# Conditioned quantized FFN: TensorE started on unused products, weight loads held back, and the rounding of x moved to VectorE

**Profiler page.** The page is one execution under the profiler, slowest core; times in us unless marked ns, Lnnn a source line. Parts: engine busy times, 40 slices in busy tenths (PEclk is TensorE's granted clock), DMA queues, the critical chain, the costliest instruction groups (busy, mean ns, idle before and its releaser), DMA issues.

```text
span 94.2 us, 1224 instructions; the slowest of 8 cores (92.8 to 94.2 us)
## 1 busy us (share of the span) xinstructions
PE 84.3 (89%) x354; PEld 65.7 (70%) x354; DVE 72.3 (77%) x147; ACT 62.6 (66%) x98; POOL 40.5 (43%) x51
## 2 busy tenths in 40 slices
PE   0059899999999999999999999999999999999930
PEld 0047587878888778788786787878778887768810
DVE  0440497767669897999899998999999777799670
ACT  0440725527587888879879697987978778688200
POOL 1087106000000219876937478484765808248000
PEclk9999999999999999999999999999999999999995
DMA  1899999629799200000000000000000000000084
GB/s 32 241 182 279 302 302 268 204 60 159 202 221 244 59 0 0 0 0 0 0 3 0 7 0 0 0 0 0 0 0 0 3 0 7 0 0 3 0 303 142
DMA packets 4855, 7.60 MB, mean 81 GB/s; under 512 B 1040, under 2 KB 2544, under 8 KB 4848
## 3 DMA queue, kind: packets, MB, share of 16 engines
q1 hardware_dynamic: 3664, 5.35, 22.6%
q10 hardware_dynamic: 864, 1.12, 4.5%
q0 software_dynamic: 320, 1.05, 3.5%
HBM read 6.46 MB, written 1.05 MB: 80 GB/s over the span
## 4 chain that ended last, share of the span: by engine, by line
PE 84%; DMA 8%; SPq 1%; ACT 1%; DVEq 1%; issue 1%; DVE 0%
PE psum L895 23%; PE psum L898 22%; PE psum L920 11%; PE psum L912 11%; PE psum L831 9%; DMA x_in<-xT 8%; PE psum L864 4%; PE psum L873 4%; PE psum L845 1%; DVEq L100 1%; ACT x_hi L420 1%; ACT wc_hi L424 1%; SPq L288 0%; SPq L287 0%; SPq L285 0%
## 5 line engine op out<-in xcount | busy, mean ns | idle before, releaser
L895 PE MATMUL psum<-y_hi,gu_w 128*128 128x512 f32 (+1 forms) x88 | 35.8, 407 | 0.0
L898 PE MATMUL psum<-y_lo,gu_w 128*128 128x512 f32 (+1 forms) x88 | 34.8, 395 | 0.0
L691 DVE TENSOR_SCALAR psum<-psum,ratios 128x512 f32<-128x512 f32 (+1 forms) x31 | 22.9, 756 | 3.0 <-PE psum L898 2.7
L455 ACT ACTIVATE psum<-psum,ratios 128x512 f32<-128x512 f32 (+1 forms) x33 | 21.4, 667 | 3.7 <-PE psum L898 3.6
L474 ACT ACTIVATE psum<-psum,ratios 128x512 f32<-128x512 f32 x34 | 20.5, 661 | 2.5 <-PE psum L920 2.5
L895 PEld LDWEIGHTS psum<-y_hi,gu_w 128*128 128x128 f32 (+1 forms) x88 | 16.3, 186 | 6.5 <-ACT psum L455 1.2
L898 PEld LDWEIGHTS psum<-y_lo,gu_w 128*128 128x128 f32 (+1 forms) x88 | 16.4, 186 | 3.5
L344 POOL TENSOR_SCALAR d_w<-d_sum 128x512 fp32r<-128x512 uint8 (+1 forms) x11 | 6.9, 630 | 24.0 <-DVE d_sum L645 23.8
L920 PE MATMUL psum<-x_lo,d_w 128*128 128x512 f32 (+1 forms) x44 | 17.2, 395 | 0.0
L912 PE MATMUL psum<-x_hi,d_w 128*128 128x512 f32 (+1 forms) x44 | 17.2, 395 | 0.0
L366 POOL TENSOR_TENSOR x_lo<-h_in,x_hi 128x512 fp32r<-128x512 f32 x10 | 12.9, 1294 | 0.8
(11 more groups left out here) (59 smaller groups left out, 91.9 us busy)
## 6 DMA issues: line engine op xcount, KB each, us to landing
x_in<-xT SPq DMA_DIRECT2D x4, 256.0 KB, 2.7
wc_in<-wcT ACTq DMA_DIRECT2D x4, 256.0 KB, 7.8
q_gu_sb<-q_gu SPq DMA_DIRECT2D x4, 192.0 KB, 8.7
outT<-x_in SPq DMA_DIRECT2D x3, 256.0 KB, 2.4
q_gu_sb<-q_gu SPq DMA_DIRECT2D x2, 304.0 KB, 6.4
q_d_sb<-q_d SPq DMA_DIRECT2D x2, 224.0 KB, 5.5
zw_gu<-z_gu SPq DMA_DIRECT2D x1, 256.0 KB, 13.8
outT<-x_in SPq DMA_DIRECT2D x2, 128.0 KB, 2.5
```

The costliest lines, as they stand in the source:

```text
L455: act.activation(gu_ps[0:n, bank, :], gu_ps[0:n, bank, :], ACT.Copy, scale=r_gu[0:n, m, 0, g:g + 1]).then_inc(gu_passed[bank], 1)
L691: dve.tensor_scalar(gu_ps[0:n, bank, :], gu_ps[0:n, bank, :], r_gu[0:n, m, 1, g:g + 1], None, ALU.mult).then_inc(gu_passed[bank], 1)
L895: pe.matmul(out, w, y_hi[:, g, :], start=(g == 0), stop=False, skip_group_check=(g > 0))
L898: pe.matmul(out, w, y_lo[:, g, :], start=False, stop=True, skip_group_check=(g > 0)).then_inc(gu_filled[bank], 1)
```

**Old kernel.**

- time, median of 3 (us): 96.33 (96.09 to 96.51)
- profiled execution: time, span (us): 96.4, 94.2
- spans of the 8 cores (us): 92.8 to 94.2
- mean granted TensorE clock by core: 0.990 to 1.000
- PE busy: 84.3 us, 89%
- VectorE busy: 72.3 us, 77%
- ScalarE busy: 62.6 us, 66%
- GpSimd busy: 40.5 us, 43%
- chain that ended last: PE 84%, DMA 8%, all others 1% or less each
- moved by DMA: 7.60 MB

**Computes.**

```python
def cond(x, adapter_mapping, W, b, lora_As, lora_Bs):          # 512 -> 512
    base_out = jnp.einsum('bti,oi->bto', x, W) + b
    A = lora_As[adapter_mapping]                               # rank 16, 32 slots
    Bm = lora_Bs[adapter_mapping]
    lora_h = jnp.einsum('bti,bir->btr', x, A)
    return base_out + jnp.einsum('btr,bro->bto', lora_h, Bm) * 2.0

def ffn(y, qweight_gu, qzeros_gu, scales_gu, qweight_down, qzeros_down, scales_down):
    w_gu = dequant(...)       # 4 bit: scale[g] * (w - (zero[g] + 1)), groups of 128 rows, 512 x 2752
    inter = jnp.einsum('bsh,hf->bsf', y, w_gu)
    gate, up = inter[..., :1376], inter[..., 1376:]
    h = jax.nn.silu(gate) * up
    w_d = dequant(...)        # 1376 x 512
    return jnp.einsum('bsf,fh->bsh', h, w_d)

out = x + ffn(cond(x, ...), ...)      # x is (128, 32, 512), float32
```

**Change tried.** Five products of a constant tile, whose result nobody reads, run on TensorE ahead of the first real ones; GpSimd sets the tile. SyncE waits until the last quarters of x and of the dense weights have landed before it issues the first quantized words and zeros, and it issues the column constants after x's second quarter instead of its first. VectorE rounds all four quarters of x, and ScalarE only the weights.

```diff
--- before.py
+++ after.py
@@ -180,12 +180,12 @@
         q_gu_loaded = [sem(f"q_gu_loaded{i}") for i in range(3)]
         q_d_loaded = [sem(f"q_d_loaded{i}") for i in range(3)]
 
-        warm_step, dve_step = sem("warm_step"), sem("dve_step")
+        warm_step, dve_step, gate_set = sem("warm_step"), sem("dve_step"), sem("gate_set")
         rows_made, odd_made, odd_filled, odd_taken = (sem("rows_made"), sem("odd_made"), sem("odd_filled"),
                                                       sem("odd_taken"))
         inverse_made, ratios_made, squares_made = sem("inverse_made"), sem("ratios_made"), sem("squares_made")
         x_hi_made, x_lo_made, wc_hi_made = sem("x_hi_made"), sem("x_lo_made"), sem("wc_hi_made")
-        wc_lo_made, first_x_hi_made = sem("wc_lo_made"), sem("first_x_hi_made")
+        wc_lo_made = sem("wc_lo_made")
         a_turned, a_made = sem("a_turned"), sem("a_made")
         ranks_filled, ranks_made = sem("ranks_filled"), sem("ranks_made")
         cond_filled, y_hi_made, y_lo_made = sem("cond_filled"), sem("y_hi_made"), sem("y_lo_made")
@@ -221,9 +221,6 @@
         def gu_made_of(m):
             return (first_gu_made, m + 1) if m < PREPARED else (gu_made, m + 1 - PREPARED)
 
-        def x_hi_of(k):
-            return (x_hi_made, k) if k else (first_x_hi_made, 1)
-
         def gu_bank(m, half):
             return m % 2 * 2 + half
 
@@ -285,7 +282,10 @@
                 sp.dma_start(x_in[:, k, :], xT[k * P:(k + 1) * P, :]).then_inc(x_loaded[k], 16)
                 if k == 0:
                     sp.dma_start(ints_sb[:], ints).then_inc(ints_loaded, 16)
+                if k == 1:
                     sp.dma_start(columns_sb[:], columns).then_inc(columns_loaded, 16)
+            sp.wait_ge(x_loaded[KT - 1], 16)
+            sp.wait_ge(wc_loaded[KT - 1], 16)
             load_z_gu(0)
             load_q_gu(0, range(0, EARLY))
             load_z_d(0)
@@ -309,6 +309,7 @@
         @block.gpsimd
         def _(pool):
             pool.memset(warm[:], 0.0).then_inc(warm_step, 1)
+            pool.memset(gate[:, 0, 0:LN], 1.0).then_inc(gate_set, 1)
 
             def gather(out, table, rows_of, loaded):
                 pool.indirect_dma_start(out, None, table, bass.IndirectOffsetOnAxis(ap=rows_of, axis=0)
@@ -415,10 +416,6 @@
             act.wait_ge(warm_step, 1)
             act.activation(warm[:], warm[:], ACT.Silu).then_inc(warm_step, 1)
 
-            def x_high(k):
-                act.wait_ge(x_loaded[k], 16)
-                act.activation(x_hi[:, k, :], x_in[:, k, :], ACT.Copy).then_inc(x_hi_made, 1)
-
             def w_high(k):
                 act.wait_ge(wc_loaded[k], 16)
                 act.activation(wc_hi[:, k, :], wc_in[:, k, :], ACT.Copy).then_inc(wc_hi_made, 1)
@@ -427,9 +424,7 @@
                 act.wait_ge(a_turned, g + 1)
                 act.activation(a_sb[:, g, :], gu_ps[:, g, :], ACT.Copy).then_inc(a_made, 1)
 
-            w_high(0)
-            for k in range(1, KT):
-                x_high(k)
+            for k in range(KT):
                 w_high(k)
             def first_weights(m):
                 act.wait_ge(gu_summed, m + 1)
@@ -532,12 +527,12 @@
                 instruction.then_inc(dve_step, 1)
                 dve.wait_ge(dve_step, steps[0])
 
-            def first_x_high():
-                dve.wait_ge(x_loaded[0], 16)
-                dve.tensor_copy(x_hi[:, 0, :], x_in[:, 0, :]).then_inc(first_x_hi_made, 1)
+            def x_high(k):
+                dve.wait_ge(x_loaded[k], 16)
+                dve.tensor_copy(x_hi[:, k, :], x_in[:, k, :]).then_inc(x_hi_made, 1)
 
             def x_low(k):
-                dve.wait_ge(*x_hi_of(k))
+                dve.wait_ge(x_hi_made, k + 1)
                 dve.tensor_tensor(x_lo[:, k, :], x_in[:, k, :], x_hi[:, k, :].bitcast(F32),
                                   ALU.subtract).then_inc(x_lo_made, 1)
 
@@ -653,14 +648,17 @@
                                   rank_mask.unsqueeze(2).to_broadcast([P, LB, T]), ALU.mult
                                   ).then_inc(ranks_made, 1)
 
-            first_x_high()
+            x_high(0)
             adapter_rows()
             for k in range(3):
+                if k >= 1:
+                    x_high(k)
                 x_low(k)
                 if k == 2:
                     check_groups()
                     invert_scales()
                 w_low(k)
+            x_high(3)
             x_low(3)
             count_odd()
             w_low(3)
@@ -832,11 +830,11 @@
                               start=(k == 0 and w is wc_hi and v is x_hi), stop=False)
 
             def cond_high(k):
-                cond_part(k, wc_hi, x_hi, (wc_hi_made, k + 1), x_hi_of(k))
+                cond_part(k, wc_hi, x_hi, (wc_hi_made, k + 1), (x_hi_made, k + 1))
                 cond_part(k, wc_hi, x_lo, (wc_hi_made, k + 1), (x_lo_made, k + 1))
 
             def cond_low(k):
-                cond_part(k, wc_lo, x_hi, (wc_lo_made, k + 1), x_hi_of(k))
+                cond_part(k, wc_lo, x_hi, (wc_lo_made, k + 1), (x_hi_made, k + 1))
 
             def turn_adapters(g):
                 pe.wait_ge(a_loaded[g], 16)
@@ -844,6 +842,10 @@
                     part = slice(k * P, (k + 1) * P)
                     mm = pe.transpose(gu_ps[:, g, part], a_rows[:, g, part], ident[:])
                 mm.then_inc(a_turned, 1)
+
+            pe.wait_ge(gate_set, 1)
+            for _ in range(5):
+                pe.matmul(gu_ps[:, 0, 0:LN], gate[:, 0, 0:P], gate[:, 0, 0:LN], start=True, stop=True)
 
             cond_high(0)
             cond_low(0)
```

**Estimate beforehand.** The prediction took TensorE waiting for data, opening with x's second quarter, as the bound. Starting that quarter at 8.8 instead of 11.2 us saves 2.4 us, less 0.2 us for short waits: 94.1 us, range 93.1 to 95.7 us.

**Effect.** The edit saved 0.7% of the run time.

The changed kernel takes 95.56 us (95.41 to 95.74), against 96.35 us (96.09 to 96.51) for the one before: a ratio of 0.993, 95% interval 0.9903 to 0.9957. It is faster by 0.8 us where 2.2 us had been forecast. Run once more on another chip it gave a ratio of 0.998 (0.9949 to 1.0015), so the size of this gain is not settled; the intervals of the two hardly overlap.

The account below looks back on a forecast made before the run.

Parts of the forecast that it names:

- Which path bound the start: Opening of the kernel: TensorE waits for x's second quarter, landing at 9.99 us, and starts it at 11.22 us.
- If they bring the clock up: Unused products ahead of the first quarter: its twelve products then need 2.9 us and end near 8.7 us.
- the 2.4 us: Saving at the start of TensorE's second quarter, forecast to move from 11.2 to 8.8 us.
- The start of the second quarter: On TensorE, near 8.8 us: data at 7.5 to 8.5 us with held loads, plus one 0.63 us rounding.
- As TensorE is saturated behind, nearly all of it should reach the end: After the second quarter TensorE runs back to back, so nearly all of the 2.4 us saved shortens the total time.
- new short waits: Allowance of 0.2 us taken off the 2.4 us saved, for waits newly appearing after the change.
- strongest way to the other side: Held quantized words reach VectorE at 24.2 us, masked ranks wait, time about 100 us; slower was given 0.07.

**Why the prediction was wrong: on two cores there was no lead, and on six it ran into VectorE's way behind the quantized words.**

The time was forecast to fall by 2.2 us and fell by 0.8 us. The main cause of the measured outcome: the change took one path away and a second one lay about 1 us behind it. That second path goes from the first quantized words through VectorE's queue, worked off in order, to y's low parts, and takes 6.0 us. On the six cores where the clock rose in time, TensorE's second quarter started 2.0 us earlier in the mean, and y's low part only 0.9 us. The path is shown to bind by lengthening it alone, by 1.2 us of extra operations: the median span of the changed kernel's cores went from 93.35 to 94.45 us (on another chip; the kernel before has 93.6 and 93.7 us on the two) and its time from 96.2 to between 98.1 and 98.2 us, while the kernel before stayed where it was (ratio 1.001, 0.998 to 1.004). A second cause stands beside it in the traced execution: on two cores the clock did not rise in time, and the slowest core of all, 93.6 us, is one of them; the slowest on the VectorE path has 93.4 us.

- **Which path bound the start: right for the traced core, too simple for the chip.** The prediction took the late second quarter of x as the opening limit. On core 5, the one in the page, it was. On five of the eight cores the slow first quarter ran straight into the second with no wait listed, and on a sixth with 0.06 us, so the low clock itself was the limit there.
- **"If they bring the clock up": held on six of eight cores; counting the gain on all was a step that failed.** On cores 0 and 1 of the trace after, the unused products ended at 5.78 us, TensorE stood idle for 0.74 and 0.51 us until the first weights were rounded, and the real products still went at 0.43 us. Their second quarter started at 10.99 and 11.04 us, and they ended at 93.4 and 93.6 us. The forecast named the condition, then counted the 2.4 us as if it held on each core. The slowest of eight needs it on all. This was not needed for the loss, as a second trace of the same kernel, on another chip, had the clock up on every core by the fifth real product and took 96.05 us. The Trainium skill, "TensorE: Matmul & The Clock Gate", Part 1, says that "the default state is throttled, and activity releases the throttle", and gives 426.7 ns from start to start for 512 columns at the lower level; the traces' 0.43 us agree. It adds that the moment of the rise varies from run to run, by 0.5 us either way; here the products were fast at 5.7 us on some cores and only near 10 us on others, with the unused ones starting at 1.14 us on all, so the spread was wider.
- **The start of the second quarter: right where the clock rose, but partly for another reason.** Forecast near 8.8 us; 8.5 to 9.4 us on six cores. The prediction had the held loads make room for it, and said that without them the second quarter would still come at 11.2 us. With the hold taken out of the changed kernel it started at 9.1 to 9.8 us on six cores. So the hold was not what brought it; the column constants, moved behind x's second quarter, are the likely reason and were not moved alone. That the number came out is in part luck.
- **"As TensorE is saturated behind, nearly all of it should reach the end": this step failed.** A saturated engine shows that nothing else was later, not by how much the next one was early. The number could be read from the trace before. The words were first used at 19.62 us there, VectorE's way behind them takes 6.0 us, so 25.6 us; y's low part started at 26.28 us, and on the way VectorE had waited for TensorE's ranks (the adapters' products):

```profile
26.28 1.53 DVE L684 SCALAR_TENSOR_TENSOR y_lo<-psum,columns_sb,y_hi 128x512 fp32r<-128x512 f32 x2 [1.04 <-ACT y_hi L448]
...
DVE ranks L651 <- PE psum L864: 0.5, 1, 0.5
```

  The slack was 0.7 us on that core, the slowest, and 0.4 to 2.3 us on all eight. Of 2.4 us saved on TensorE only this much could pass, unless the words came earlier. The 0.2 us taken off for "new short waits" was the mis-sized term: it measured 1.1 us on the six cores with the clock up (2.0 us less 0.9 us).
- **The hold does not bring the words earlier.** They were used at 18.2 to 19.6 us before and at 18.2 to 20.0 us after. The prediction's strongest way to the other side had this mechanism with the wrong size: it put their arrival at 24.2 us and the time at 100 us. Issued behind x and the weights they took 4.4 us instead of 8.7 us, and the mechanism took part of the gain instead of reversing it. A third possibility, a gain capped by the words at their old time, was missing among the outcomes.
- **Neither part is shown to work alone, and the best time came with both limits moved.** Without the unused products the ratio was 1.000 (0.9974 to 1.0031); with seven of them instead of five and the full hold 1.000 (0.9956 to 1.0039); with seven and the words released one quarter earlier 0.987 (0.98 to 0.9939), 95.1 us. What the rounding of x on VectorE is worth was not run alone. Nor is it settled why the first five executions were better (0.993) than those on the second chip (0.998); in the second trace the last weights were rounded 1.0 us later in the mean and the words, which are held behind them, used 0.7 us later.

**What to carry to other kernels.**

Before counting a saving on a saturated engine, follow the next path that joins it (here: words landed, plus the in-order work of VectorE, against the start of the operation where both meet) and cap the gain at that slack, core by core. When a transfer is held back to speed up another, write down when its data are used now and when they would be, as both the gain and the cost are there. When the benefit is a state that has to be reached on every core, forecast the slowest of them, not the one in the page.

**What the runs showed of the hardware.**

TensorE's clock does not answer to activity ahead of time in a fixed way. Ten recorded passes back to back, from 1.14 to 5.78 us, left cores 0 and 1 at 0.43 us per product until about 10 us, after 0.5 to 0.7 us of idle time; core 6, with 0.63 us of idle time, had the higher level at once, and with three unused products two cores had it after 2.1 us of idle time. Where no wait was listed between unused and real products (14 cores in three traces: five products, five without the hold, seven) the higher level was there by the fifth real product. The granted clock of the records does not show this first low stretch: in the trace before it reads 1.00 from 5 to 8 us on core 5, where products took 0.43 us each. A wait in the middle can cost more than its length: with VectorE's way made longer, one core waited 1.9 us for the ranks between 22 and 26 us and was then granted 0.50 for 2 us and 0.67 for 2 more. Another waited as long and two 1.6 us, and these kept 1.00; what decides is not shown.
